# A graph transformer's edge messages: the exponentials in a PSUM bank of their own, the one-hot fills on two banks

### Which function is being tuned?

```python
att = jnp.einsum('ehd,ehd->eh', q[dst], k[src]) / scale
att = jnp.nan_to_num(jnp.clip(att, -50.0, 50.0), nan=0.0, posinf=50.0, neginf=-50.0)
m = jax.ops.segment_max(att, dst, num_segments=n)
ex = jnp.exp(att - m[dst])
s = jax.ops.segment_sum(ex, dst, num_segments=n)
alpha = ex / (s[dst] + 1e-16)
msg = (v[src] * alpha[:, :, None]).reshape(-1, D)
aggr = jax.ops.segment_sum(msg, dst, num_segments=n)
```

### What was edited?

ScalarE takes each unit's exponential twice: first into PSUM bank 5, where VectorE reads it as the second input of the messages' product, then, as before, into the last columns of `msg` in SBUF, which the summing matmuls read. The product waits for the first of the two, the matmuls for both. The first waits for the product of the unit before, since all units share the one bank. Bank 5 is taken from the fills, which go through banks 3 and 4.

```diff
-FILL_BANKS = 3
+FILL_BANKS = 2
...
+        def exps(l, u):
+            ts = LAYERS[l].tiles_of(u)
+            return psum[:, 5, 0:ts * H].rearrange("p (t h) -> p t h", h=H)
...
             one_hots_made(e, fill(n, "hot", 0), fills_before(l, 2 * u + 3))
             e.wait_ge(msg_ready, n + 1)
+            e.wait_ge(exp_ready, 2 * n + 2)
             bank_free(e, bank_use[l, u, "edges"], True)
...
                 one_hots_made(e, fill(n, "hot", 1), fills_before(l, 2 * u + 3))
                 e.wait_ge(msg_ready, n + 1)
+                e.wait_ge(exp_ready, 2 * n + 2)
                 bank_free(e, bank_use[l, u, "edges"], True)
...
             e.wait_ge(score_ready, n + 1)
+            if n >= 1:
+                e.wait_ge(msg_ready, n)
+            e.activation(exps(l, u), att[:, n % 2, 0:ts], ACT.Exp).then_inc(exp_ready, 1)
             if n >= 2 and u + 2 >= LAYERS[l].nu:
                 e.wait_ge(edge_summed, n - 1)
             e.activation(msg[n % 2][:, 0:ts, D:MW], att[:, n % 2, 0:ts], ACT.Exp).then_inc(exp_ready, 1)
...
-            e.wait_ge(exp_ready, n + 1)
+            e.wait_ge(exp_ready, 2 * n + 1)
             e.tensor_tensor(msg[n % 2][:, 0:ts, 0:D].rearrange("p t (h d) -> p t h d", d=HD),
                             values.rearrange("p t (h d) -> p t h d", d=HD),
-                            msg[n % 2][:, 0:ts, D:MW].unsqueeze(3).to_broadcast([P, ts, H, HD]), ALU.mult
+                            exps(l, u).unsqueeze(3).to_broadcast([P, ts, H, HD]), ALU.mult
                             ).then_inc(msg_ready, 1)
```

### What did one profiled run look like?

How to read it: one execution, slowest core, us unless ns; L and a number is a source line. 1 busy time by engine, 2 the same in 40 slices (tenths; PEclk the granted TensorE clock), 3 DMA queues, 4 the chain that set the end, 5 groups by cost and what they waited for, 6 DMA issues and landing times.

```text
span 3689.2 us, 74225 instructions
## 1 busy us (share of the span) xinstructions
PE 3100.8 (84%) x25656; PEld 2460.5 (67%) x25656; DVE 2917.9 (79%) x6187; ACT 1813.4 (49%) x4404; POOL 2574.6 (70%) x2470
## 2 busy tenths in 40 slices
PE   3984679898898998998997588888888889889896
PEld 3763467676676776776775466766677677767675
DVE  8986678898788888788886367787787878878886
ACT  1331135455455554555554345555555555545565
POOL 1007777777777777777775577777777777777774
PEclk7775689999999998999998699999999999999998
DMA  3015345555555555555553455555555555555552
GB/s 86 23 42 177 113 142 164 158 172 159 157 162 161 172 161 157 166 154 162 158 175 105 134 162 164 174 175 162 168 176 168 172 170 178 174 168 164 167 180 74
DMA packets 426827, 558.32 MB, mean 151 GB/s; under 512 B 78430, under 2 KB 345020, under 8 KB 426256
## 3 DMA queue, kind: packets, MB, share of 16 engines
q0 software_dynamic: 117504, 321.02, 29.6%
q1 hardware_dynamic: 301442, 225.28, 20.1%
q10 hardware_dynamic: 7506, 7.20, 0.6%
HBM read 527.79 MB, written 25.44 MB: 150 GB/s over the span
## 4 chain that ended last, share of the span: by engine, by line
POOL 46%; PE 18%; issue 15%; DVE 15%; ACT 3%; DMA 1%; DVEq 0%; POOLq 0%; SPq 0%
POOL kv_ring L1969 35%; POOL arena L1969 11%; PE psum L958 3%; DVE scratch L1704 2%; DVE kv_ring L1401 2%; DVE scratch L1680 2%; PE psum L1032 2%; DVE att L1689 2%; PE psum L1015 2%; PE psum L1069 2%; PE psum L1048 2%; PE psum L999 1%; PE psum L834 1%; DVE work L1384 1%; PE psum L1129 1%
## 5 line engine op out<-in xcount | busy, mean ns | idle before, releaser
L1969 POOL DMA_INDIRECT kv_ring<-kv_table,src_idx x1840 | 1931.3, 1050 | 641.8 <-issue 557.4
L1234 ACT ACTIVATE scratch<-psum 128x512 f32<-128x512 f32 (+1 forms) x1228 | 699.0, 570 | 505.6 <-PE psum L968 344.6
L1969 POOL DMA_INDIRECT arena<-kv_table,src_idx x608 | 625.1, 1028 | 189.7 <-issue 184.5
L958 PE MATMUL psum<-arena 128*128 128x256 f32 x2156 | 630.0, 412 | 110.4 <-ACT scratch L1234 110.0
L958 PEld LDWEIGHTS psum<-arena 128*128 128x128 f32 x2156 | 379.1, 195 | 235.6 <-ACT scratch L1234 143.7
L1689 DVE TENSOR_REDUCE att<-scratch 128x64 f32<-128x1024 f32 (+1 forms) x460 | 535.3, 1164 | 0.2
L1680 DVE TENSOR_TENSOR scratch<-psum,kv_ring 128x1024 f32<-128x1024 f32 x230 | 280.6, 1220 | 300.2 <-DMA kv_ring<-kv_table,src_idx 245.7
L1245 ACT COPY arena<-psum 128x512 f32<-128x512 f32 x616 | 326.7, 532 | 303.2 <-PE psum L958 296.6
L1269 ACT ACTIVATE scratch<-att 128x64 f32<-128x64 f32 (+1 forms) x460 | 117.2, 255 | 688.2 <-DVE att L1695 682.0
L999 PEld LDWEIGHTS psum<-q_win,scratch 64*128 64x128 f32 x4896 | 327.4, 204 | 172.5 <-issue 167.7
L999 PE MATMUL psum<-q_win,scratch 64*128 64x128 f32 x4896 | 389.1, 303 | 63.4 <-DVE scratch L1680 56.7
(11 more groups left out here) (252 smaller groups left out, 4679.1 us busy)
## 6 DMA issues: line engine op xcount, KB each, us to landing
arena<-kv_table SPq DMA_DIRECT2D x154, 896.0 KB
kv_ring<-kv_table,src_idx POOLq DMA_INDIRECT x1840
q_win<-q_table SPq DMA_DIRECT2D x612, 32.0 KB
work<-kv_table SPq DMA_DIRECT2D x98, 128.0 KB
q_win<-q_table SPq DMA_DIRECT2D x154, 64.0 KB
arena<-kv_table,src_idx POOLq DMA_INDIRECT x608
work<-q_table SPq DMA_DIRECT2D x98, 64.0 KB
kv_table<-work SPq DMA_DIRECT2D x49, 128.0 KB, 1.9
```

The lines of the kernel that those rows point to most:

```text
L958: mm = e.matmul(to[:, t % 2 * 2 * D:(t % 2 + 1) * 2 * D], hot_source[:, t * P:(t + 1) * P], source_rows[m % 2][:, t, :], start=True, stop= ...
L1234: e.activation(to[:, at:at + width], apart[k % FILL_BANKS][:, 0:width], ACT.Relu, bias=1.0, scale=-1.0).then_inc(apart_read, 1)
L1969: e.indirect_dma_start(kv[m % RING_KV][:, t, :], None, kv_table[l], bass.IndirectOffsetOnAxis(ap=src_idx[:, c * T + t:c * T + t + 1], axis ...
```

### How fast was the old version?

| | before |
|---|---|
| median of the timed runs | 3679.3 us (3674.26 to 3687.34) |
| the profiled execution | 3691.22 us, span 3689.2 us |
| TensorE busy (PE) | 3100.8 us, 84% of the span |
| VectorE busy (DVE) | 2917.9 us, 79% |
| GpSimd busy (POOL) | 2574.6 us, 70% |
| ScalarE busy (ACT) | 1813.4 us, 49% |
| chain that ended last | POOL 46%, PE 18%, issue 15%, DVE 15%, ACT 3%, DMA 1% |
| granted TensorE clock, mean | 0.905 |

### Faster or slower?

New time over old: 1.0073, so slower.

The changed kernel takes 3713.05 us (median of 10 runs, 3702.09 to 3716.82) against 3684.95 us before (10 runs, 3674.26 to 3691.81): a ratio of 1.0073, 95% interval 1.006 to 1.0086. It is slower by 28 us. The granted TensorE clock is no reason for it: its mean was 0.905 in the profiled execution before and 0.922 after.

The account below looks back on a forecast made before the run. The prediction took GpSimd's gathers to set the pace in the stages that the change touches. From 3679 us it took 210 for quicker gathers and gave back 55 for waits: 3524, predicted as 3525 us, between 3460 and 3625.

Parts of the forecast that it names:

- The gathers' stretch: Gathers beginning during the messages' product take 1.68 us against 0.95 during the products' multiplication; 230 us in all are stretch.
- nine tenths of the stretch: Share of the 230 us put on the messages' product, about 210 us, freed by reading one input from PSUM.
- 55 us for all that comes back: Part of the 210 us estimated to return as waits on TensorE, from two fill banks and TensorE's own limit.
- the rival: TensorE stops at most fills until ScalarE, held by the scores' wait, has read: about 3750 us; slower 0.08.
- The second exponential: On ScalarE, busy for half of the span, behind the first exponential; delays only what comes next there.
- TensorE at 97%: With gathers 6% quicker, TensorE is left at about 97% in the tightest stretch, so part returns as waits.

### Why was the prediction wrong?

The main cause of the slowdown is the loss of the third fill bank, one of the PSUM banks through which TensorE hands one-hot matrices and rows to ScalarE. Two runs that differ in it alone show its price. In both the gathers are quick, because a sum with one SBUF input stands in for the messages' product (the messages are left out), and there is one exponential: on three banks the kernel took 3571 us, on two 3696. So the bank cost 125 us, and the quick gathers had brought only 113 against the 3684 before. From 3696 to the 3713 of the changed kernel are 17 us more, for the second exponential and the real product together.

These steps add up to the 28 us lost because each is the difference of two neighbouring runs, and their sizes depend on the order. In the old kernel with its slow gathers the same bank cost 58 us (3742 in place of 3684), and from there quick gathers bring only 46 (3742 to 3696). Either way quick gathers and the lost bank together leave the kernel 12 us slower (3696 against 3684).

- **The gathers' stretch was read rightly.** The prediction said that a gather which begins while the messages' product reads two SBUF operands is held up (1.68 us in place of 0.95), that about 210 us of gather time hang on it, and that a product with one PSUM input would free them. GpSimd's gathers fell from 2556 to 2343 us, by 213, to a mean of 957 ns, and the product kept its length (1213 ns before, 1207 after on chunks in the ring). That nine tenths of the stretch belong to this product was a guess with no row behind it; 213 of 230 us bore it out, so the closeness of the 210 is partly luck. The Trainium skill's page "SBUF — State Buffer", section "Who interferes with whom", says that a VectorE instruction with two SBUF inputs contends with a GpSimd instruction that reads SBUF. This case's traces agree for an indirect DMA, whose indices lie in SBUF: the gathers' mean goes from 1044 to 957 ns in the changed kernel, and to 957 also where nothing but the operation in the product's place was changed; with nothing but the third bank taken away it stays at 1038.

- **The step that failed first: 55 us for all that comes back.** The prediction took 210 us off the end and gave back 55, for slower fills and for TensorE's limit together. What came back was 241 us: the gathers gave 213, and the kernel is 28 slower. Two terms were in the 55, and both were too small. The first is the next limit. With the stretch gone, three fill banks and one exponential, the kernel took 3571 us: of 213 us, 113 reached the end. VectorE's waits for gathered rows fell by 169 us, from 294 to 125, but its waits for TensorE and ScalarE rose by 50 (316 to 366), and GpSimd, now ahead, waited 115 us for a free ring buffer where it had waited 16. The loop of TensorE, ScalarE and VectorE was closer behind the gathers than the forecast had it.

- **The step that failed second: the price of a bank.** The prediction named the rival (TensorE stops at fills until ScalarE, held by the exponential's wait for scores, has read), put it at 3750 us and gave "slower" a chance of 0.08. It was what happened, at a smaller size. The 3750 does not follow from the terms given for it: twice 110 us more idle on top of 3679 would be 3899, or 3689 with the 210 us kept. TensorE's largest waits at fills rose from 141 to 262 us, not to three times, and they grew at the fills of one-hots, not at the row fills that the prediction looked at. Over the whole list of waits, TensorE's matmuls waited for ScalarE 214 us in 204 waits before, 207 in 195 with quick gathers on three banks, and 313 in 438 with the same on two: 106 us more, where the run lost 125. How many of these waits stand behind the exponential was not counted.

- **Why the price of the bank doubles** with quick gathers is argued, not shown. In the old kernel two banks made TensorE's matmuls wait 101 us more for ScalarE, but VectorE then waited 63 us less for gathered rows (294 to 231): part of the new wait fell into time that was lost already. With quick gathers that relief is 11 us (125 to 114).

- **The second exponential** was said to cost little, behind the first. It and the product's PSUM input cost about 17 us together, 3713 against 3696; they were not measured apart.

- **"TensorE at 97%" was the wrong measure of the limit.** In the stretch from 900 to 1500 us, where the prediction looked for it, TensorE's busy time fell from 545 to 535 of 600 us, and the gathers from 441 to 419. No engine was full there. The chain that ended last ran over TensorE, VectorE and ScalarE for 84% of the span (36% before), each of them in its fixed order: they set the pace by their waits for each other, not by their busy time.

Why a whole bank had to go for 64 columns of exponentials: the Trainium skill's page "PSUM — Partial Sum Buffer", section "PSUM bank collisions raise a hardware error", says that two engines must not access one bank in the same partitions at the same time. No run here shows it. A version with the exponentials in PSUM and three fill banks was not run, so how much of the 113 us it would keep stays open.

### What carries over to other kernels?

Before taking a buffer from a chain between two in-order engines, find what its reader can stand still for (here ScalarE at the exponential, 682 us in all before the change), and price the buffer by a run with that one buffer gone. A gain on the engine that sets the pace counts only as far as the next limit: here the gathers took 213 us less, VectorE had 294 us of waits for their rows, and still only 113 us reached the end. And a buffer's price is to be taken in the faster kernel: 58 us with slow gathers was 125 us with quick ones.

### What did the runs show of the hardware?

- An indirect DMA issued by GpSimd is held by a VectorE operation that reads two SBUF operands, and not by one of the same length that reads PSUM and SBUF, nor by a sum with one SBUF input: 1.68 us for a gather that began during the first against 0.95 during the second, and means of 1044 ns against 957 and 957 over 2448 gathers. The reverse was not seen: the messages' product takes about the same time (1213 and 1207 ns) in both.
- A product of 128 x 1024 values with its broadcast input in PSUM takes 1207 ns, with it in SBUF 1213 ns: the place of the input makes no difference to its length. The exponential's write to PSUM (227 ns in the mean) is no longer than the one to SBUF (255 ns before, 241 right behind it in the changed kernel).
